# Rearranging the attention stage and the head of the scan's stage in a two-layer attention, spline, state-space and expert kernel

**Profile.** The page is one execution under the profiler, slowest core; times in us unless marked ns, Lnnn a source line. Parts: engine busy times, 40 slices in busy tenths (PEclk is TensorE's granted clock), DMA queues, the critical chain, the costliest instruction groups (busy, mean ns, idle before and its releaser), DMA issues. The chain is left out here.

```text
span 1711.8 us, 26419 instructions
## 1 busy us (share of the span) xinstructions
PE 1506.1 (88%) x6484; PEld 1090.1 (64%) x6485; DVE 1191.0 (70%) x2107; ACT 917.4 (54%) x1373; POOL 1101.0 (64%) x659
## 2 busy tenths in 40 slices
PE   4897865799999999999992645999999999999996
PEld 2343334566666776676662633887888888888885
DVE  4777855688888888888877578565666666556653
ACT  3454345676666676676653645454444554445442
POOL 2321224699999999999980232666766666666664
PEclk9898976899999999999996655999999999999998
DMA  7211243389988989898897221788988888888875
GB/s 255 89 60 55 88 139 93 79 175 184 227 199 187 209 193 194 182 233 186 178 175 263 102 90 40 171 192 180 206 199 193 188 191 190 196 186 182 195 143 100
DMA packets 102784, 281.96 MB, mean 165 GB/s; under 512 B 13729, under 2 KB 16194, under 8 KB 91458
## 3 DMA queue, kind: packets, MB, share of 16 engines
q0 software_dynamic: 43520, 155.57, 45.8%
q1 hardware_dynamic: 56578, 120.95, 23.8%
q10 hardware_dynamic: 2624, 4.72, 0.8%
HBM read 151.92 MB, written 133.46 MB: 167 GB/s over the span
## 5 line engine op out<-in xcount | busy, mean ns | idle before, releaser
L1806 POOL DMA_INDIRECT out_x<-D_y,D_rows x144 | 267.0, 1854 | 88.2 <-issue 45.2
L961 POOL TENSOR_TENSOR B_E<-B_dtu,B_BC 128x512 f32<-128x512 f32 (+3 forms) x121 | 307.0, 2610 | 21.7 <-DMA B_BC<-bc_d 21.3
L967 POOL TENSOR_TENSOR B_E<-B_E,B_BC 128x1536 f32<-128x1536 f32 x64 | 230.7, 3605 | 55.4 <-DVE B_E L856 46.0
L856 DVE TENSOR_TENSOR_SCAN B_E<-bank,B_E 128x512 f32<-128x512 f32 x192 | 230.0, 1211 | 47.5 <-ACT bank L745 42.7
L745 ACT ACTIVATE bank<-B_dtv,negA 128x512 f32<-128x512 f32 x256 | 173.2, 688 | 156.6 <-DVE B_E L856 94.7
L669 PE MATMUL bank<-B_Wd,B_inter 128*128 128x512 f32 x512 | 227.0, 596 | 1.5 <-DVE B_inter L844 0.9
L1771 POOL DMA_INDIRECT D_rows<-rows_d,D_source x144 | 148.5, 1031 | 122.8 <-DMA out_x<-D_y,D_rows 68.3
L1585 PE MATMUL bank<-W_gu_hi,D_xT_hi 128*128 x580 | 211.0, 364 | 1.0 <-issue 0.9
L1586 PE MATMUL bank<-W_gu_lo,D_xT_hi 128*128 x580 | 196.8, 339 | 0.0
L1694 DVE SCALAR_TENSOR_TENSOR D_inner<-D_sil,D_rows,bank 128x128 f32<-128x128 f32 x145 | 50.2, 346 | 201.0 <-ACT D_sil L1648 156.6
L1648 ACT ACTIVATE D_sil<-bank 128x192 f32<-128x192 f32 x145 | 48.0, 331 | 259.8 <-PE bank L1591 182.8
(11 more groups left out here) (283 smaller groups left out, 3420.2 us busy)
## 6 DMA issues: line engine op xcount, KB each, us to landing
y_d<-B_E POOLq DMA_DIRECT2D x64, 1024.0 KB, 10.6
B_BC<-bc_d SPq DMA_DIRECT2D x128, 256.0 KB, 6.5
W_raw_gu<-in_wgu SPq DMA_DIRECT2D x64, 384.0 KB
W_raw_d<-in_wd SPq DMA_DIRECT2D x64, 256.0 KB
rows_d<-C_row SPq DMA_DIRECT2D x4, 1090.0 KB, 5.0
X<-in_x SPq DMA_DIRECT2D x4, 1024.0 KB, 8.8
dt_d<-A_dtv SPq DMA_DIRECT2D x4, 1024.0 KB, 3.9
y_d<-A_du SPq DMA_DIRECT2D x4, 1024.0 KB, 6.0
```

The costliest lines, as they stand in the source:

```text
L856: v.tensor_tensor_scan(state, dA[m % 2][:, :], E[:, s % NR, c, :], 0.0, ALU.mult, ALU.add).then_inc(s_done, 1)
L961: g.tensor_tensor(E[:, s % NR, c:end, :], dtu[:, at:at + end - c, :], spread(BC[op % NBC][:, :], end - c), ALU.mult).then_inc(dbu_done, 1)
L967: g.tensor_tensor(E[:, s % NR, 0:NW, :], E[:, s % NR, 0:NW, :], spread(BC[op % NBC][:, :], NW), ALU.mult).then_inc(prod_done, 1)
L1806: g.indirect_dma_start(a["out"], bass.IndirectOffsetOnAxis(ap=rows[i][:, ROW - 1:ROW].bitcast(U32), axis=0), ysb[:, i, :], None, compute_o ...
```

**Old kernel.**

- median of 3 runs: 1709.99 us
- profiled execution, its own time: 1713.56 us
- its span: 1711.8 us
- busy over the span: PE 1506.1 us (88%), DVE 1191.0 (70%), POOL 1101.0 (64%), ACT 917.4 (54%)
- 0 to 40 us: PE busy 17.71 us, DMA share 0.76
- 240 to 280 us: PE busy 21.18 us, granted TensorE clock 0.62
- 280 to 320 us: PE busy 21.16 us, granted clock 0.73
- 440 to 800 us: PE busy 357.92 us, POOL 349.43, DVE 305.32, granted clock 1.00

**Task.**

```python
# x: (4, 512, 512); ctx_1024: (4, 512, 256); all float32
x = x + cross_attention(layernorm(x), ctx_1024, Wq, bq, Wk, bk)
#   q = ctx Wq^T + bq; k = ctx Wk^T + bk; x_m = layernorm(x) @ softmax(q k^T)     (per batch, 512 x 512)
x = x + spline_ffn(layernorm(x), gate_cp, up_cp, down_cp)
#   gate_w, up_w, down_w = Catmull-Rom interpolation of control points, 2048 x 512 each
#   down_w(silu(h gate_w^T) * (h up_w^T))
x = x + state_space(ctx_1024, layernorm(x), in_proj_w, conv_w, conv_b, x_proj_w, dt_proj_w, dt_proj_b, A_log, D)
#   u = silu(causal_conv4(in_proj(ctx)) + conv_b); dt_low, B, C = split(x_proj(u)); dt = softplus(dt_proj(dt_low) + dt_proj_b)
#   state = state * exp(dt * A) + dt * u * B      (a scan over 512 steps, 16 states, 512 channels)
#   y = (sum_n state * C + D * u) * silu(z)
x = x + experts(layernorm_free(x), router top 8 of 32, gate_proj, up_proj, down_proj)
```

**Modification.** In block A the loads are issued in the order of their use and waited for in groups. The rows of the next batch are normalized by ScalarE, with `shift` = -mean * rstd, instead of by VectorE. GpSimd's addition of 1 in the softplus goes to ScalarE, and the exponentials of the attention come before the copy of the x_proj result. GpSimd's product for the next batch's coefficients comes after `dtu`, and the wait of the output product is split by bank. The store of `dtu` is put behind that of the coefficients.

In block B the first six units use three pairs of PSUM banks, `down`'s first coefficients have a buffer of their own, the first statistics cover 8 tiles instead of 4, and the turns stand in pairs between the products, the last of them in rounds 1 and 2 after the `add`s of the round before.

```diff
 # block A, SyncE: loads
-            for dst, name in ((ident[:, :], "ident"), (wqT[:, :, :], "wqT"), ...
-                sp.dma_start(dst, a[name]).then_inc(ld_w, 16)
-            for b in range(NB):
-                sp.dma_start(X[:, b * LT:(b + 1) * LT, :], ...).then_inc(ld_x, 16)
-            load_ctx(0)
+            sp.dma_start(inwT[:, :, :], a["inwT"]).then_inc(ld_in, 16)
+            load_ctx(0)
+            sp.dma_start(convw[:, :, :], a["convw"]).then_inc(ld_in, 16)
+            sp.dma_start(convb[:, :], a["convb"]).then_inc(ld_in, 16)
+            load_x(0, ld_first)
+            for dst, name in ((wqT[:, :, :], "wqT"), ... (ident[:, :], "ident")):
+                sp.dma_start(dst, a[name]).then_inc(ld_qk, 16)
+            for dst, name in ((xpT[:, :, :], "xpT"), ... (alog[:, :, :], "alog")):
+                sp.dma_start(dst, a[name]).then_inc(ld_w, 16)
+            for b in range(1, NB):
+                load_x(b, ld_x)
 # block A, TensorE
-            pe.wait_ge(ld_w, 16 * NW)
+            pe.wait_ge(ld_in, 16 * 3)
...
-                pe.wait_ge(dt_abs, b * 4 + 4)
-                pe.wait_ge(dt_pos, b * 4 + 4)
-                pe.wait_ge(aT_sb, b * 4 + 4)
                 for t in range(LT):
+                    pe.wait_ge(dt_abs, b * 4 + t + 1)
+                    pe.wait_ge(dt_pos, b * 4 + t + 1)
                     for k in range(KC):
+                        if t == 0:
+                            pe.wait_ge((aT_act, aT_dve)[k // 2], b * 2 + k % 2 + 1)
 # block A, ScalarE
+            def normal(b):
+                act.wait_ge(ln_step, b * 5 + 5)
+                if b:
+                    act.wait_ge(xT_ps, b * 4)
+                for t in range(LT):
+                    act.activation(xn[:, t, :], X[:, b * LT + t, :], ACT.Identity, bias=shift[:, t:t + 1], scale=rstd[:, t:t + 1]).then_inc(xn_done, 1)
...
+                silu(b, 0)
                 act.wait_ge(qk_ps, b * 2 + 2)
                 act.activation(kT[:, :], bank[1][:, :], ACT.Identity, bias=bk[:, 0:1]).then_inc(qk_sb, 1)
+                silu(b, 1)
+                silu(b, 2)
+                turned(b, 0)
+                turned(b, 1)
+                silu(b, 3)
+                turned(b, 2)
+                turned(b, 3)
+                for m in range(4):
+                    act.wait_ge(row_max, b * 4 + m + 1)
+                    act.activation(att[:, m, :], bank[2 + m][:, :], ACT.Exp, ...).then_inc(att_exp, 1)
                 act.wait_ge(xd_ps, b + 1)
...
                 act.activation(xdbl[:, :], bank[6][0:R + 2 * NS, :], ACT.Copy).then_inc(xd_sb, 1)
-                for m in range(4):
-                    act.activation(att[:, m, :], bank[2 + m][:, :], ACT.Exp, ...).then_inc(att_exp, 1)
...
+                act.activation(one[:, :, :], ex[:, :, :], ACT.Identity, bias=1.0).then_inc(sp_one, 1)
...
+                if b < NB - 1:
+                    normal(b + 1)
+                    prepare(ACT.Silu)
 # block A, VectorE
-                if b < NB - 1:
-                    normal(b + 1)
                 for n in range(3):
                     v.wait_ge(c_hi, b * 3 + n + 1)
                     v.tensor_tensor(coef[LOW, n, :], bank[2 + n][LOW, :], coef[LOW, n, :], ALU.subtract).then_inc(c_lo, 1)
 # block B
-        FIRST, REST = range(LT), range(LT, NT)
+        FIRST, REST = range(2 * LT), range(2 * LT, NT)
+        def pair(n):
+            return (n % 3 if n < NU else n % 2)
 # block B, TensorE
             for unit in range(NU):
                 weights(unit, unit, 0)
-            for t in FIRST:
-                turn(t)
+                if unit == 2 or unit == 3:
+                    two_turns(2 * (unit - 2))
             for jj in range(NB * NJ):
...
                 gate_up(jj, 0)
-                if jj == 1:
-                    for t in range(2 * LT, NT):
-                        turn(t)
-                    pe.wait_ge(hT_done, NT)
+                if jj == 0:
+                    two_turns(4)
...
+                if jj == 1 or jj == 2:
+                    pe.wait_ge(add_done, 4 * jj)
+                    two_turns(4 * jj + 4)
                 gate_up(jj, 1)
-                if jj == 0:
-                    for t in range(LT, 2 * LT):
-                        turn(t)
+                if jj < NB - 1:
+                    two_turns(4 * jj + 6)
 # block B, VectorE
             mult(0, 0)
             weigh_last(0)
+            turn_lo(4)
+            turn_lo(5)
+            ln_first(REST[:LT])
+            scan(1, 0)
+            scan(1, 1)
+            turn_lo(6)
+            turn_lo(7)
             ln_sums(REST, 1)
-            scan(1, 0)
-            ln_scale(REST, 1)
-            for t in range(4, 8):
...
             scan(1, 2)
             scan(1, 3)
+            ln_scale(REST, 1)
```

More of the change, by code:

```diff
@@ L250, in _ @@
                 mm.then_inc(xd_ps, 1)
+                pe.wait_ge(xT_sb, b * 4 + 4)
                 pe.wait_ge(xd_sb, b + 1)
                 for k in range(KC):
-                    pe.matmul(bank[(7, 0, 1, 6)[k]][:, :], dpT[:, k * P:(k + 1) * P], xdbl[0:R, :], start=True, stop=True).then_inc(dt_ps, 1)
+                    pe.matmul(bank[O_BANK[k]][:, :], dpT[:, k * P:(k + 1) * P], xdbl[0:R, :], start=True, stop=True).then_inc(dt_ps, 1)
                 pe.wait_ge(att_done, b * 4 + 4)
@@ L274, in _, with prepare, silu, turned @@
         def _(act):
-            act.wait_ge(ld_w, 16 * NW)
-            act.activation(alog[:, :, :], alog[:, :, :], ACT.Exp).then_inc(negA_exp, 1)
+            def prepare(function):
+                act.activation(warm[:, :], convb[:, 0:1], function, scale=0.0)
             def root(b):
-                act.wait_ge(ln_var, b + 1)
+                act.wait_ge(ln_step, b * 5 + 3)
                 act.activation(rstd[:, :], rstd[:, :], ACT.Sqrt).then_inc(ln_root, 1)
-            root(0)
+            def normal(b):
+                act.wait_ge(ln_step, b * 5 + 5)
+                if b:
+                    act.wait_ge(xT_ps, b * 4)
+                for t in range(LT):
+                    act.activation(xn[:, t, :], X[:, b * LT + t, :], ACT.Identity, bias=shift[:, t:t + 1], scale=rstd[:, t:t + 1]).then_inc(xn_done, 1)
+            def silu(b, e):
+                act.wait_ge(conv_done, b * 4 + e + 1)
+                act.activation(u[:, e, :], conv[:, e, :], ACT.Silu, bias=convb[:, e:e + 1]).then_inc(u_done, 1)
+            def turned(b, k):
+                act.wait_ge(xT_ps, b * 4 + k + 1)
+                act.activation(XT[:, k, :], bank[(6 + k) % 8][:, :], ACT.Copy).then_inc(xT_sb, 1)
+            act.wait_ge(ld_in, 16 * 3)
+            prepare(ACT.Sqrt)
             for b in range(NB):
                 for e in range(KC):
+                    if b == 0 and e == 2:
+                        root(0)
+                        prepare(ACT.Silu)
                     act.wait_ge(in_ps, b * 4 + e + 1)
                     act.activation(conv[:, e, :], bank[2 + e][:, :], ACT.Copy, scale=convw[:, e, TAPS - 1:TAPS]).then_inc(conv_seed, 1)
+                if b == 0:
+                    normal(0)
+                    act.wait_ge(ld_qk, 16 * 5)
                 act.wait_ge(qk_ps, b * 2 + 1)
                 act.activation(qT[:, :], bank[0][:, :], ACT.Identity, bias=bq[:, 0:1]).then_inc(qk_sb, 1)
[L288 to L292, removed]
                 if b:
@@ L295, in _ @@
                     act.wait_ge(du_done, b)
[L296 to L301, removed]
+                silu(b, 0)
+                act.wait_ge(qk_ps, b * 2 + 2)
+                act.activation(kT[:, :], bank[1][:, :], ACT.Identity, bias=bk[:, 0:1]).then_inc(qk_sb, 1)
+                silu(b, 1)
[5 more added lines that the diff above has]
+                turned(b, 3)
+                if b == 0:
+                    act.wait_ge(ld_w, 16 * 5)
+                    act.activation(alog[:, :, :], alog[:, :, :], ACT.Exp).then_inc(negA_exp, 1)
+                for m in range(4):
+                    act.wait_ge(row_max, b * 4 + m + 1)
+                    act.activation(att[:, m, :], bank[2 + m][:, :], ACT.Exp, bias=nmax[:, m:m + 1], accum_out=rsum[:, m:m + 1]).then_inc(att_exp, 1)
                 act.wait_ge(xd_ps, b + 1)
@@ L305, in _ @@
                 act.activation(xdbl[:, :], bank[6][0:R + 2 * NS, :], ACT.Copy).then_inc(xd_sb, 1)
-                for m in range(4):
-                    act.wait_ge(row_max, b * 4 + m + 1)
-                    act.activation(att[:, m, :], bank[2 + m][:, :], ACT.Exp, bias=nmax[:, m:m + 1], accum_out=rsum[:, m:m + 1]).then_inc(att_exp, 1)
                 for k in range(KC):
                     act.wait_ge(dt_ps, b * 4 + k + 1)
-                    act.activation(ex[:, k, :], bank[(7, 0, 1, 6)[k]][:, :], ACT.Abs, bias=dpb[:, k:k + 1]).then_inc(dt_abs, 1)
+                    act.activation(ex[:, k, :], bank[O_BANK[k]][:, :], ACT.Abs, bias=dpb[:, k:k + 1]).then_inc(dt_abs, 1)
+                for k in range(2):
+                    act.wait_ge(aT_ps, b * 4 + k + 1)
```

(167 more changed lines are left out.)

114 lines of the change are left out of this document (71 added, 43 removed).

**Outcome.** New time over old: 0.9573, so faster.

| | kernel before | kernel changed |
|---|---|---|
| median | 1710.45 us (4 runs, 1708.39 to 1712.96) | 1641.22 us (4 runs, 1630.86 to 1643.89) |
| profiled execution: its time, its span | 1713.56, 1711.8 us | 1630.86, 1629.0 us |
| block A, to block B's first instruction | 247.3 us | 191.8 us |
| block B, to block C's first instruction | 658.0 us | 640.5 us |
| blocks C and D, to the end | 806.5 us | 796.7 us |

The ratio is 0.9573, 95% interval 0.9547 to 0.9599: 69 us faster, within the range of the forecast and 1 us from the time forecast. The two profiled executions are 82.8 us apart; 73.0 of that is there when block C begins (55.5 from block A, 17.5 from block B). The other 9.8 us lie in blocks C and D, whose code is the same in both; the profiled execution of the changed kernel is the fastest of its four.

A forecast was written before the change was run, and what follows sets the result against it. The prediction held both places bound by TensorE's stream and what it waits for, not busy time. Start 13, batches 38 and block B's head 20 sum to 71 us, taken as 68: 1642 us, range 1615 to 1678.

The forecast's parts named there:

- head of block B: Block B: first product about 8 us earlier, second product of round 1 about 30, about 10 given back: 20 us.
- loads in order of use: Block A: needed loads issued first bring TensorE's first product from 21.84 us to near 6: 13 us gained.
- the four batches of block A: Block A: 10 us gained at each of three boundaries and 8 in the last batch: 38 us.
- sum, less 3 for imperfect overlap: Whole kernel: 13 + 38 + 20 = 71 us, taken as 68 for terms that overlap less well.
- Start: Block A: first product near 6 us, but the first batch then waits about 3 us for its own normalization.
- End of each batch: Block A: moving VectorE's 9.23 us of normalization to ScalarE ends the 3.23 us TensorE wait and slow projection: 6 us.
- Clock: Block A: projection behind TensorE's wait takes 10.13 us against some 7 for 16 products; counted within 6 us per batch.
- Exponentials: Block A: exponentials ahead of the copy remove 2.33 us before the transposes and, with finer waits, 3 more behind.
- The way to the other side: Blocks A and B: VectorE's statistics and turns stall rounds, ScalarE limits batches, 8 us new waits: 1718 us; slower 0.03.

**Why the prediction was right.**

The forecast was 1642 us and the kernel took 1641.2. **The main cause:** block A, the attention stage, became 55.5 us shorter (its end moved from 247.3 to 191.8 us), because TensorE no longer waits there: for its first loads, for VectorE at the end of each batch, and for the attention's exponentials. Of these 55.5 us, 15.5 are the earlier first product, 26.6 are waits in the four batches (TensorE idle for 9.4 us instead of 35.9), and 13.4 are the same products at a higher granted clock. The head of block B gave 17.5 us more (658.0 to 640.5 us).

| step of the forecast | forecast | found |
|---|---|---|
| loads in order of use | 13 us | 15.5 us in the trace; undoing the order alone cost 16.0 to 19.5 |
| the four batches of block A | 38 us | 40.0 us in the trace (first product to end of block: 225.5 to 185.5) |
| head of block B | 20 us | 17.5 us |
| sum, less 3 for imperfect overlap | 68 us | 73.0 us at the start of block C, 69 by the medians |

That the forecast came within 1 us is luck in part. The four runs of the changed kernel spread over 13 us, and the errors of the terms cancel. The forecast counted 10 us for each of three boundaries between batches and 8 for the last batch; the trace has 2.9, 11.8, 13.9 and 11.4. Start and first batch together brought 18.4 us of the 23 forecast, the other three batches 37.1 of 28.

**Start.** It was forecast that an early first product would be partly paid back by the first batch waiting for its own normalization. The wait came (3.47 us), but the first batch still took 52.8 us, against 55.7 before, and with the loads put back into the old order it took 52.5 us although x was loaded ahead of the context: the wait comes from the order of the program, in which VectorE begins the statistics 6.7 to 6.8 us after the first product in both, and not from the load. So all of the earlier start was kept, and it is the first batch's own gain that stayed small.

**End of each batch.** It was forecast that VectorE's normalization, ahead of the coefficients' subtraction that TensorE awaits, costs about 6 us per batch with the slow start behind it. With these four instructions back in their old place, block B began at 215.3 us instead of 191.8 to 195.4: 19.8 to 23.4 us for three boundaries, 6.6 to 7.8 each. The reason was not looked for in the forecast, and it is not VectorE's load. One such instruction takes 540 ns when GpSimd is idle; the one that fell beside GpSimd's product of 4.76 us took 4.74. Put one place earlier on the same engine, before GpSimd is released, the four took 1.91 us instead of 8.01 and the whole kernel 1651.5 us instead of 1671.1. So the overlap cost the time, and ScalarE was only one way to avoid it. The Trainium skill has the mechanism ("SBUF — State Buffer", section "Who interferes with whom"): a `tensor_scalar` in a two-port mode needs the port pair that VectorE shares with GpSimd, and whoever issues first holds it for the whole instruction. The traces agree: the instruction begun 0.17 us ahead of GpSimd's product took its 0.54 us, the next one 4.74 us beside 4.76. That these instructions ran in a two-port mode no run here shows.

**Clock.** A wait of TensorE could cost a second time. After 3.23 us of idleness the projection's 16 products took 10.13 us at a mean granted clock of 0.70, part of it at 1.2 GHz; without the pause they take 7.03 us at 1.00. The forecast had this in its sum, as 10.13 against some 7. Over the four batches the granted clock rose from 0.87 to 0.94, and the same 472 products kept TensorE busy for 176.1 us instead of 189.6. Not every pause costs it: with the exponentials alone put back TensorE paused four times before the transposes, 8.3 us in all, and was busy for 178.3 us, against 176.1 to 180.9 in three executions of the changed block A.

**Exponentials.** This term was mis-sized. The forecast gave the new order of ScalarE and the finer waits 5 us per batch, of which 2.33 were the wait before the transposes in the first batch. In the kernel before that wait was 2.33 us in two batches and 0.82 in the other two, and the one before the output product 0.87 to 0.96. With the exponentials alone put back (the finer waits stayed), block B began at 201.5 us, 6.2 to 9.7 us later, so about 2 us per batch: the wait before the transposes was real (0.69 to 3.06 us), the other 3 us did not follow from it.

**What stays unassigned.** Undone one at a time, the loads, the normalization and the exponentials account for 42.0 of 52.0 us, or for 52.6 of 55.5, depending on which of the two ends of the same block A one counts from (195.3 or 191.8 us). The other 3 to 10 us belong to parts that were not undone singly: GpSimd's addition, the split waits and the order of ScalarE's passes. The trace shows one wait among them, 1.37 us in each batch for ScalarE's copy of the turned rows, 5.5 us in all, which is gone.

**Head of block B.** It was forecast that the first product would come 8 us earlier, the second product of round 1 about 30, and that 10 would be given back in rounds 1 and 2. The trace has 8.2 and 31.1, and 13.6 given back by the end of the block (8.0 to 11.3 in the four other kernels with this block B, which last 635.4 to 638.5 us there). The forecast named three bank pairs and the pairs of turns together. With two pairs instead of three the first product came 2.7 us later, and block B lasted 639.6 us against 635.4 to 640.5 with three: the pairs of turns, the earlier statistics and the separate coefficient buffer bring the block's gain, and the third pair little that could be told from this spread. Which of these other three brings how much was not tried.

**The way to the other side.** The forecast's rival let the longer statistics on VectorE and the turns behind scans cancel the gain. The sign of it is there, a wait of 5.72 us for VectorE's product before round 1's weights, but the kernel before had one of 9.38 us for statistics and normalization. ScalarE did not become the limit of a batch: TensorE follows from batch to batch without a wait.

With the old block B behind the new block A, block B took 657.1 us, so the two gains are separate and add.

**What to carry to other kernels.**

Price a short instruction by what runs beside it: four that took 1.9 us alone took 8 to 9 beside GpSimd, and moving them ahead of the instruction that releases GpSimd did as much, within 3.6 us, as moving them to another engine. Follow the engine that sets the end from batch to batch, and look at the granted clock behind its pauses too: three pauses of 4.4 to 4.6 us cost 13.6 us of waiting and 6.3 us of slower products, while four of 0.7 to 3.1 us cost no clock that could be told. In a head that several engines share, time to the first product is not yet time saved: 31 us gained there came down to 17.5 at the end of the block.

**What the runs showed of the hardware.**

A tiny instruction can be caught too. In the head of block B a VectorE instruction on 128x8 values takes 0.17 us, and 2.37 us when GpSimd runs a product. The changed kernel's timelines of VectorE and GpSimd:

```profile
198.49 0.17 DVE L987 SCALAR_TENSOR_TENSOR B_dtu<-B_dtu 128x8 f32<-128x8 f32 x1
...
228.84 0.18 DVE L985 RECIPROCAL B_dtu<-B_dtu 128x8 f32<-128x8 f32 x1
229.06 2.37 DVE L987 SCALAR_TENSOR_TENSOR B_dtu<-B_dtu 128x8 f32<-128x8 f32 x1
...
227.97 3.44 POOL L1074 TENSOR_TENSOR B_E<-B_E,B_BC 128x1536 f32<-128x1536 f32 x1 [5.43 <-DVE B_E L951]
```

It ends with GpSimd's instruction (227.97 + 3.44 = 231.41, 229.06 + 2.37 = 231.43), and it stands in the chain to the product that TensorE awaited for 5.72 us. Not every kind is caught: the reciprocal of the same shape just before it took 0.18 us beside the same product. VectorE's three subtractions of the coefficients, which read one operand from PSUM, took 1.90 us beside GpSimd (from 100.69 us, with GpSimd busy from 100.73, in the kernel with the normalization ahead of the step sizes), and the same in the kernel before, from 75.47 us, when GpSimd had just finished. The same block A also ended at different times, at 191.8 us in one execution and at 195.1 and 195.3 in two others: from 120 to 138 us the granted clock was 1.00 in the first, 0.81 and 0.91 in the others, behind the same instructions.
